# Graph attention kernel: the last chunk of each group fetched row by row through the SyncE and ScalarE queues

## The diff under test

Chunk 31 of every group but group 0 is no longer gathered by GpSimd. VectorE writes the tail indices, as byte offsets, to a table in HBM (tails_lin). In each step SyncE loads 128 of these offsets into one partition of ri, reads them into registers eight at a time, and issues one transfer of 256 bytes for each of the rows 0 to 79, in three parts between its other loads (32, 32, 16); ScalarE does so for rows 80 to 127 at the start of its step, ahead of its exponentials. Both first wait until ScalarE has scaled the whole group that held this half of G. VectorE waits for the rows with four semaphores more, before chunk 31. The diff:

```diff
--- before.py
+++ after.py
@@ -5,7 +5,7 @@
 
 
 def gnn_kernel(nc, x, src, dst, etype, rel, W, out):
-    f32, i32, bf16, u16 = mybir.dt.float32, mybir.dt.int32, mybir.dt.bfloat16, mybir.dt.uint16
+    f32, i32, bf16, u16, u8 = mybir.dt.float32, mybir.dt.int32, mybir.dt.bfloat16, mybir.dt.uint16, mybir.dt.uint8
     ALU, ACT, AX = mybir.AluOpType, mybir.ActivationFunctionType, mybir.AxisListType
 
     L = 128
@@ -25,6 +25,8 @@
     TOP = 14
     COLS = TOP * L
     RP, RC = 125, E // 125
+    ROW = 4 * D
+    assert T == D
     assert RP * RC == E and E + N <= L * COLS
     FC = COLS - RC
     assert L * FC <= N and N - L * FC <= RC
@@ -40,6 +42,7 @@
     tab = [nc.dram_tensor(f"rows{k}", [NP, D], f32, kind="Internal").ap() for k in range(HOPS)]
     types_lin = nc.dram_tensor("types_lin", [COLS * L], bf16, kind="Internal").ap()
     marks_d = nc.dram_tensor("marks_d", [COLS, MW], f32, kind="Internal").ap()
+    tails_lin = nc.dram_tensor("tails_lin", [COLS * L], i32, kind="Internal").ap()
     firsts = nc.dram_tensor("firsts", [COLS], f32, kind="Internal").ap()
     lasts = nc.dram_tensor("lasts", [COLS + 1], f32, kind="Internal").ap()
     links_d = nc.dram_tensor("links", [NGRP + 1, 2, CG], f32, kind="Internal").ap()
@@ -156,10 +159,11 @@
             heads_in = sem("heads_in")
             fill, const, edges, wloads, xloads, prep, zrow = (sem(n) for n in ("fill", "const", "edges", "wloads", "xloads", "prep", "zrow"))
             w_tr, w_ev, pt_tr, pt_ev, pt_mm, pt_out, pt_hi, pt_mid, prepb = (sem(n) for n in ("w_tr", "w_ev", "pt_tr", "pt_ev", "pt_mm", "pt_out", "pt_hi", "pt_mid", "prepb"))
-            marked, ends_ok, typ_ok, ends_out, ends_in, chain_ok, first_in, metaw = (sem(n) for n in (
-                "marked", "ends_ok", "typ_ok", "ends_out", "ends_in", "chain_ok", "first_in", "metaw"))
+            marked, ends_ok, typ_ok, tail_ok, ends_out, ends_in, chain_ok, first_in, metaw = (sem(n) for n in (
+                "marked", "ends_ok", "typ_ok", "tail_ok", "ends_out", "ends_in", "chain_ok", "first_in", "metaw"))
             k_rdy, v_rdy, k_tr, v_tr, k_ev, v_ev, held_ok = (sem(n) for n in ("k_rdy", "v_rdy", "k_tr", "v_tr", "k_ev", "v_ev", "held_ok"))
 
+            tailr = [t.bitcast(i32).rearrange("p (b c) -> p b c", c=L) for t in (held[:, :], swap[:, :, :].rearrange("p k n -> p (k n)"))]
             held_at = []
             HALF = [(0, 8), (8, TOP)]
             PASSES = 2 * 11 + 1
@@ -242,6 +246,9 @@
                 sp.wait_ge(zrow, 32)
                 sp.wait_ge(typ_ok, 1)
                 sp.dma_start(types_lin.rearrange("(b p e) -> p b e", p=L, e=L), typb[:, :, :]).then_inc(metaw, 16)
+                sp.wait_ge(tail_ok, 2)
+                for k in range(2):
+                    sp.dma_start(tails_lin[k * COLS * L // 2:(k + 1) * COLS * L // 2].rearrange("(b p e) -> p b e", p=L, e=L), tailr[k]).then_inc(metaw, 16)
                 sp.wait_ge(ends_ok, 1)
                 sp.dma_start(firsts.rearrange("(a c) -> a c", a=1), headO[0:1, :]).then_inc(ends_out, 16)
                 sp.dma_start(lasts[1:COLS + 1].rearrange("(a c) -> a c", a=1), headO[L - 1:L, :]).then_inc(ends_out, 16)
@@ -256,7 +263,7 @@
                 sp.wait_ge(chain_ok, 1)
                 sp.dma_start(links_d, chain[:, 4:6, :]).then_inc(metaw, 16)
                 sp.dma_start(first_ix, chix[:, :]).then_inc(metaw, 16)
-                sp.wait_ge(metaw, 64)
+                sp.wait_ge(metaw, 96)
 
             @block.gpsimd
             def _(gp):
@@ -512,6 +519,10 @@
                 at.link(nc.vector.tensor_copy(ixt[:, :], payO[:, 0, 0:2 * CG]))
                 nc.vector.tensor_scalar(ixs[:, :, :].rearrange("l p u -> l (p u)"), ixt[:, :], T.bit_length() - 1, None, ALU.logical_shift_right).then_inc(ix_ok, 2)
                 at.link(nc.vector.tensor_copy(typi[:, :].rearrange("p (b c) -> p b c", c=L), payT))
+                for k in range(2):
+                    nc.vector.tensor_scalar(tailr[k].rearrange("p b c -> p (b c)"), typi[:, k * COLS // 2:(k + 1) * COLS // 2], -T, 2,
+                                            ALU.bitwise_and, ALU.logical_shift_left).then_inc(tail_ok, 1)
+                dve.wait_ge(tail_ok, 2)
                 at.link(nc.vector.tensor_scalar(typi[:, :], typi[:, :], T - 1, None, ALU.bitwise_and))
                 nc.vector.tensor_copy(typb[:, :, :].rearrange("p b c -> p (b c)"), typi[:, :]).then_inc(typ_ok, 1)
 
@@ -630,6 +641,9 @@
         bank = lambda scope, name, parts=L: pb(scope, name, [parts, 4 * L])
         fpl, fdl, mtl, lkl = ([sem(f"{n}{p}") for p in range(2)] for n in ("fpl", "fdl", "mtl", "lkl"))
         tbl = [sem(f"tbl{p}") for p in range(2)]
+        ril, ri_free = sem("ril"), sem("ri_free")
+        act_turns = sem("act_turns")
+        rowg = [[sem(f"rowg{p}{j}") for j in range(4)] for p in range(2)]
         lr_ok, cst, acc0, oht_ok, x_ok, lg_ok, lt_ok, az_ok, row_ok, d_ok, col_ok, ae_ok, ar_ok, w_ok, ws_ok, sc_ok, y_ok, acc_ok = (sem(n) for n in (
             "lr_ok", "cst", "acc0", "oht_ok", "x_ok", "lg_ok", "lt_ok", "az_ok", "row_ok", "d_ok", "col_ok", "ae_ok", "ar_ok", "w_ok", "ws_ok",
             "sc_ok", "y_ok", "acc_ok"))
@@ -675,6 +689,7 @@
                 lk = sb(s2, f"lk{hop}", [1, 2, 2, CG])
                 fp = sb(s2, f"fp{hop}", [1, 2, CG], i32)
                 fd = sb(s2, f"fd{hop}", [1, 2, CG], i32)
+                ri = sb(s2, f"ri{hop}", [1, 2, L], i32)
                 logit = sb(s2, f"logit{hop}", [L, 2, CG])
                 lT = sb(s2, f"lT{hop}", [CG, L])
                 fw = sb(s2, f"fw{hop}", [CG, L])
@@ -718,22 +733,47 @@
                 X0 = hop * (CHUNKS + LEAD)
                 FIRSTS = hop * (NGRP + 1) // 2
                 HL = CG // 2 * L
+                SPROWS = 80
+
+                def tails_of(g):
+                    return tails_lin[bass.ds((g * CG + CG - 1) * L, L)].rearrange("(a e) -> a e", a=1)
 
                 @block.sync
                 def _(sp):
                     sp.dma_start(tb[:, 0, :], types_lin[0:HL].partition_broadcast(2 * T)).then_inc(tbl[0], 16)
                     sp.dma_start(fp[0:1, 0, :], first_ix[0:1, :]).then_inc(fpl[0], 16)
+                    sp.dma_start(ri[0:1, 1, :], tails_of(1)).then_inc(ril, 16)
+
+                    flat = tab[hop].rearrange("n d -> (n d)").bitcast(u8)
+
+                    def rows(p, e0, e1):
+                        for e in range(e0, e1, 8):
+                            regs = [sp.alloc_register(f"tail{next(serial)}") for _ in range(8)]
+                            sp.reg_load(regs, ri[0:1, p, e:e + 8])
+                            for i, r in enumerate(regs):
+                                at = sp.snap(r, donate=True, min_val=0, max_val=N * ROW)
+                                sp.dma_start(G[e + i:e + i + 1, p, CG - 1, L:L + D].bitcast(u8), flat[bass.ds(at, ROW)].rearrange("(a d) -> a d", a=1)).then_inc(rowg[p][e // 32], 16)
 
                     def step(g, p, k, logits, sums):
                         if not logits:
                             return
+                        given = reached(g, 1)
                         if reached(g, 1):
                             sp.wait_ge(oht_ok, O0 + 4 * g)
                             sp.sem_inc(sp_turns, 1)
                         sp.dma_start(tb[:, 1, :], types_lin[bass.ds(g * 2 * HL + HL, HL)].partition_broadcast(2 * T)).then_inc(tbl[1], 16)
+                        if given:
+                            sp.wait_ge(ril, 16 * (hop * NGRP + g))
+                            sp.sem_inc(sp_turns, 1)
+                            if reached(g, 2):
+                                sp.wait_ge(sc_ok, C0 + CG * (g - 1))
+                                sp.sem_inc(sp_turns, 1)
+                            rows(p, 0, 32)
                         sp.wait_ge(oht_ok, O0 + 4 * g + 2)
                         sp.sem_inc(sp_turns, 1)
                         sp.dma_start(tb[:, 0, :], types_lin[bass.ds(g * 2 * HL + 2 * HL, HL)].partition_broadcast(2 * T)).then_inc(tbl[0], 16)
+                        if given:
+                            rows(p, 32, 64)
                         if reached(g, 1):
                             sp.wait_ge(x_ok, X0 + CG * g)
                             sp.sem_inc(sp_turns, 1)
@@ -750,7 +790,14 @@
                             sp.wait_ge(acc_ok, C0 + CG * (g - 1))
                             sp.sem_inc(sp_turns, 1)
                         sp.dma_start(fd[0:1, p, :], first_ix[bass.ds(g, 1), :]).then_inc(fdl[p], 16)
+                        if given:
+                            if reached(g, 2):
+                                sp.wait_ge(ri_free, hop * (NGRP - 1) + g - 1)
+                                sp.sem_inc(sp_turns, 1)
+                            sp.dma_start(ri[0:1, 1 - p, :], tails_of(g + 1)).then_inc(ril, 16)
+                            rows(p, 64, SPROWS)
                     steps(sp, step)
+                    sp.wait_ge(ril, 16 * (hop + 1) * NGRP)
 
                 @block.gpsimd
                 def _(gp):
```

(28 more changed lines are left out.)

## What the kernel has to compute

```python
for _ in range(2):
    a_input = concat([emb[head], emb[tail]], axis=-1)
    e = leaky_relu(sum(a_input @ W * rel_e, axis=-1), 0.2)
    ex = exp(e - segment_max(e, head)[head])
    alpha = ex / segment_sum(ex, head)[head]
    emb = segment_sum(emb[tail] * alpha[:, None], head) + emb
    emb = emb / maximum(norm(emb), 1e-12)
    res = 0.5 * res + emb
return layernorm(x + res)
```

## Where the time went without the edit

| | before |
|---|---|
| median of the runs | 5500.3 us (5499.69 to 5500.91, 2 runs) |
| profiled execution, span | 5497.0 us |
| POOL (GpSimd) busy | 3357.5 us, 61%, 3535 instructions |
| DVE (VectorE) busy | 4065.0 us, 74% |
| PE (TensorE) busy | 3011.6 us, 55%, mean granted clock 0.699 |
| ACT (ScalarE) busy | 1348.8 us, 25% |
| bytes moved by the software queue / the hardware queue | 115.57 MB in 112640 packets / 157.55 MB in 147886 packets |
| G<-rows,ixs issues, each landing after | 3520, 2.4 us |

### Its profile

How to read it: one execution, slowest core, us unless ns; L and a number is a source line. 1 busy time by engine, 2 the same in 40 slices (tenths; PEclk the granted TensorE clock), 3 DMA queues, 4 the chain that set the end, 5 groups by cost and what they waited for, 6 DMA issues and landing times. The chain is left out here.

```text
span 5497.0 us, 102617 instructions
## 1 busy us (share of the span) xinstructions
PE 3011.6 (55%) x23513; PEld 2363.7 (43%) x23525; DVE 4065.0 (74%) x14407; ACT 1348.8 (25%) x4964; POOL 3357.5 (61%) x3535
## 2 busy tenths in 40 slices
PE   4331114565666666666665676665665666566562
PEld 1221013454544444455554445444444544444451
DVE  9999996677676777777676657767777676777777
ACT  3442222221212122121212432121211212121125
POOL 0000007777777777777777267777777777777770
PEclk9655556777777777777777667777776777777675
DMA  3000003222222222222222522222222222222223
GB/s 66 0 0 0 0 4 89 55 55 53 52 55 55 55 55 51 55 54 55 55 55 51 99 62 55 55 55 55 55 55 54 52 55 55 55 54 55 53 49 71
DMA packets 260902, 276.45 MB, mean 50 GB/s; under 512 B 166869, under 2 KB 175285, under 8 KB 260526
## 3 DMA queue, kind: packets, MB, share of 16 engines
q0 software_dynamic: 112640, 115.57, 10.8%
q1 hardware_dynamic: 147886, 157.55, 9.8%
HBM read 256.78 MB, written 16.09 MB: 50 GB/s over the span
## 5 line engine op out<-in xcount | busy, mean ns | idle before, releaser
L769 POOL DMA_INDIRECT G<-rows,ixs x3456 | 3281.7, 950 | 1072.1 <-issue 1023.2
L939 DVE SCALAR_TENSOR_TENSOR acc<-acc,aS,psY 65x128 f32 x3520 | 1206.4, 343 | 817.1 <-PE psY L833 557.9
L784 PE MATMUL psX<-PT,oht 128*128 x3532 | 946.6, 268 | 1182.8 <-DVE logit L898 1042.1
L833 PE MATMUL psY<-G,wr 128*65 128x128 f32 x7040 | 1287.4, 314 | 182.5 <-DVE acc L939 163.3
L898 DVE CUSTOM_DVE_ANT_0 junk<-psX,G 128x192 f32<-128x192 f32 x3520 | 1157.3, 346 | 221.9 <-DMA G<-rows,ixs 178.7
L784 PEld LDWEIGHTS psX<-PT,oht 128*128 128x128 bf16 x3532 | 410.4, 116 | 1476.5 <-issue 1462.3
L833 PEld LDWEIGHTS psY<-G,wr 128*65 128x65 f32 x7040 | 896.5, 163 | 272.9 <-issue 237.1
L787 PE MATMUL psX<-v2lo,oht 128*128 128x128 bf16 x3532 | 958.4, 271 | 0.0
L786 PE MATMUL psX<-v,oht 128*128 128x128 bf16 x3532 | 956.5, 271 | 0.0
L785 PE MATMUL psX<-PTlo,oht 128*128 x3532 | 934.7, 265 | 0.1
L862 ACT ACTIVATE wr<-G,wS 128x64 f32<-128x64 f32 x3520 | 862.9, 334 | 0.0
(11 more groups left out here) (176 smaller groups left out, 2281.2 us busy)
## 6 DMA issues: line engine op xcount, KB each, us to landing
tb<-types_lin SPq DMA_DIRECT2D x222, 512.0 KB
G<-rows,ixs POOLq DMA_INDIRECT x3520, 2.4
G<-rows SPq DMA_DIRECT2D x28, 224.0 KB, 4.7
res<-rows SPq DMA_DIRECT2D x28, 224.0 KB, 4.8
mt<-marks_d SPq DMA_DIRECT2D x110, 48.1 KB
rows<-G SPq DMA_DIRECT2D x2, 1568.0 KB, 12.4
rows<-G SPq DMA_DIRECT2D x14, 224.0 KB, 3.6
rows<-res SPq DMA_DIRECT2D x14, 224.0 KB, 4.3
```

Source lines behind the costliest of these rows:

```text
L769: nc.gpsimd.indirect_dma_start(G[:, p, u, L:L + D], None, tab[hop], bass.IndirectOffsetOnAxis(ap=ixs[:, p, u:u + 1], axis=0)).then_inc(gat ...
L784: nc.tensor.matmul(x[:, 0:L], piece, PT[:, bass.ds(first, L)], start=True, stop=False)
L833: nc.tensor.matmul(psY[:, v % 8, :], wr[:, v // 16, v % 16, :], G[:, pq, v, 0:L], start=True, stop=True).then_inc(y_ok, 1)
L939: nc.vector.scalar_tensor_tensor(spot, spot, aS[:, pq, v:v + 1], psY[:, v % 8, :], ALU.mult, ALU.add).then_inc(acc_ok, 1)
```

## Forecast, written ahead of the run

GpSimd was taken to set the pace of both hops; 5500 us less 119 us saved plus 4 us for added vector operations and table writes gave 5385 us, with 8 in 10 between 5365 and 5480 us.

## On the chip

Run time went up by 0.87%.

The changed kernel takes 5545.9 us (median of 2 runs, 5540.4 to 5551.5) against 5500.3 us before: ratio 1.0087, 95% interval 1.0057 to 1.0116. It is a little slower. The forecast was 5385 us, inside a range up to 5480 us.

The account below looks back on a forecast made before the run.

Parts of the forecast that it names:

- 31 gathers set 39.1 us a group, 119 us saved, 4 us spent: GpSimd in both hops: 31 x 1.26 = 39.1 us a group; 119 us saved, 4 us for added vector operations and table writes.
- 80 rows are 24 us, SyncE busy under 30 of 39 us: SyncE per group: 80 loads at 300 ns, plus five old loads and register reads, stay under 30 of 39 us.
- the register reads: SyncE's reading of row offsets into registers, counted within under 30 us a group, with no size of its own.
- The strongest way to the other side: a row costs 0.5 us or more, then 5930 us: Rival on SyncE: rows at 0.5 us make 44 us a group, about 5930 us; slower by over 2% had 0.20.
- one generator or a full ring: Reason given for SyncE rows at 0.5 us or more: 128 transfers share one descriptor generator or pile up in one ring.
- the text's own formula: SyncE's work per group in the slower case: 80 x 0.5 + 4 = 44 us, making SyncE the pace.
- ScalarE has 26.7 us, where 14.4 us fit: ScalarE waits 26.7 us a group between last scaling and next exponential; its 48 rows at 0.3 us take 14.4 us.
- VectorE has four waits more, and the two will collide: VectorE gains four waits and sometimes collides with GpSimd's slightly longer pace; 1.1 us a group saved, 119 of 136 us.

Follow-up runs that it names:

- the saving alone: Changed kernel with chunk 31 not gathered, no single rows issued for it and no VectorE waits for them; 5364.1 us, ratio 0.976.
- half of the rows: Changed kernel fetching only every second block of eight rows, 40 by SyncE and 24 by ScalarE, the other 64 left out; 5400.9 us, ratio 0.9825.

## Afterwards

### Why the prediction was wrong

**The main cause.** SyncE became the pace of the kernel. It was counted at under 30 us of work a group; it needs 40.5 us and never waits, so every group lasts 40.5 us, where 31 gathers of GpSimd allow 38.9 us (25.7 groups in 1000 us with the saving alone). The measured proof is the slope: with 16 rows more on SyncE (96 instead of 80) the kernel took 6306.0 us, 7.0 us more in each of 108 steps. With nothing changed but the register loads, five of sixteen registers in place of ten of eight on SyncE and the like on ScalarE, it took 5416.0 us, 130 us less. With 16 rows moved from SyncE to ScalarE it took 5462.4 us, since ScalarE was then the limit. With the rows and VectorE's waits for them left out it took 5364.1 us. The difference to the 5545.9 us is 182 us, and (40.5 - 38.9) x 108 = 173 us explains nearly all of it.

**"31 gathers set 39.1 us a group, 119 us saved, 4 us spent": right.** The kernel with the saving alone gained 136 us, all that the 108 gathers cost. With four fulfilled waits of VectorE added, and still no row fetched, it gained 106 us against the kernel before in the same rounds; the forecast had 115.

**"80 rows are 24 us, SyncE busy under 30 of 39 us": the step that failed.** The price of one row was taken from another small load, 0.30 us, and nearly holds: 0.32 us from one row to the next (0.228 us for the transfer, 0.029 us for the move beside it, the rest between them). What was named as "the register reads" and given no price of its own is a load of 0.78 us for every eight rows. Ten of them are 7.8 us a group, and without them SyncE's 40.5 us would have been 32.7, under GpSimd's 38.9. The 80 rows with these loads take some 34.5 us. The other 6 us are the five old loads, the sixth for the offsets, the waits that are already fulfilled and 2.5 us of loop start at every second step. No instruction of this kind was in the rows that the sum was made from, but the trace of before had some: VectorE read eight values into registers in 0.60 us. With that price, and the 4 us that the text itself counts elsewhere for the old loads, the sum would have been 24 + 6 + 4 = 34 us (an estimate): 5 us of room instead of 9, and not yet the loss. Reading sixteen registers at once (1.23 us) brought 5416.0 us, 1.5% less than the kernel before.

The Trainium skill, page "DMA: Bandwidth & Descriptors", section "Latency and other measured facts", gives a floor of about 600 ns for such a load. SyncE's loads lie above it, 0.78 us for eight and 1.23 us for sixteen registers; the shortest loads of TensorE in the kernel before, of two registers, took 0.53 us, a little below. The cost also grows with the number of registers: eight more took SyncE 0.45 us more.

**"The strongest way to the other side: a row costs 0.5 us or more, then 5930 us": right engine, wrong price and wrong reason.** It was not one generator or a full ring; the row stayed at 0.3 us. With its share of the register load a row came to some 0.43 us, and the rest of SyncE's step to 6 us and not 4. By the text's own formula, 80 x 0.43 + 4, SyncE would still have been just under GpSimd's 38.9 us; both together made the 40.5. So the outcome is a loss of 0.9%, not of 8%.

**"ScalarE has 26.7 us, where 14.4 us fit": the same error, without effect on the time.** 48 rows took 20.8 us and not 14.4, and they started 7 to 8 us late, since ScalarE had to wait for the offsets that SyncE loads in the middle of its own step. ScalarE was late in every second step. With the offsets loaded early it never was, and the kernel took 5548.8 us, no better. With 64 rows, however, ScalarE became the pace itself: 5462.4 us, and 5462.5 us with early offsets.

**"VectorE has four waits more, and the two will collide": priced too low.** The forecast took 17 us off the full 136 us for both. Four waits that are always fulfilled, with no row fetched at all, lengthened the kernel with the saving alone from 5364.1 to 5398.3 us (34 us, or 26 us by the two ratios to the kernel before). The trace shows where: VectorE stalls at the start of a loop turn for 32.4 us in 13 turns without them, and for 36.2 + 27.8 us with them. In the changed kernel it is 75.4 us, and it costs nothing there, since SyncE is later still: with VectorE's loop unrolled, so that half of the stalls go, that kernel took 5545.1 us. Once SyncE was relieved by sixteen registers a load, the same unrolling brought 5416.0 down to 5369.9 us. That version beats both kernels, by 2.5% the one before (interval 2.3 to 2.6%).

The Trainium skill, page "Runtime: NRT & Kernel Launch", section "Instruction fetch mechanics", says that a taken branch to a target outside the current window of instructions must wait for a fetch. The trace agrees as to the place: in the changed kernel 2.5 us pass on SyncE between the end of the branch that closes a turn and its next instruction, and it shows nothing that SyncE waits for. Why four fulfilled waits a step add a second stall of VectorE one operation later, rather than their own time, was not settled; where the code lies in memory is a guess that no run tested.

### What to carry to other kernels

Work moved to an idle queue has to be priced with all its instructions, above all register loads. Look for the price of each in the whole trace of before, on other engines too; here it stood there, on VectorE. Where it doesn't, the price is open and the range must say so. After such a move look first for the engine that has stopped waiting: it does not stand in any list of waits, while its victims (late exponentials, stalls, waits of the gathers) fill them. And vary its load by a known amount: if the whole amount comes back in the time, it is the pace.

### What the runs showed of the hardware

- A register load of SyncE costs 0.78 us for eight and 1.23 us for sixteen values, read from one partition of SBUF; ScalarE's for eight were 0.72 to 0.92 us, VectorE's 0.60 us in the kernel before.
- 128 single transfers of 256 bytes a group, on two queues, took no longer to issue than 64, and the gathers beside them were no slower: 0.228 us each on SyncE with 80 rows there and with 40, 0.214 us on ScalarE, and a gather took GpSimd 949 ns (950 before).
- A loop start costs VectorE about 2.5 us a turn, and four fulfilled waits more in each step of its loop made that 4.9 us. With all rows' code in the other loops too it reached 5.5 (sixteen registers a load) and 5.8 us (the changed kernel), while the instruction queue moved 139 and 200 packets in 1000 us instead of 76; with half of the rows it moved 77, and the stall was 4.9 us.
- SyncE's loop start depends on its code. From the end of the branch to the next instruction it took 0.2 us in the kernel before (55 recorded instructions a turn), as with half of the rows (239) and with 64 rows on each queue (341), and 2.5 to 2.6 us with sixteen registers a load (399) and in the changed kernel (409). Where between 341 and 399 it changes, and why, no run shows.
